# A softmax shift carried as a contraction row of the scores, a new order of the units, and fourteen images per loop turn

### Which function is being tuned?

```python
# h: (32, 384, 192), 256 image patches and 128 text tokens
# layer 0 attention: 12 heads of 16; the last 32 tokens see all 384 keys, the others the first 352
attn = softmax(q @ kv^T * 16 ** -0.5) @ layernorm(kv)
# layer 0 experts: 5 of width 256, top 2, all computed and weighted
# layer 1 attention: 6 heads of 32, low-rank q, k, v, rotary, causal
attn = softmax(q @ k^T * 32 ** -0.5 + causal_mask) @ v
# layer 1 experts: 8 of width 512, top 2, with a capacity per expert
```

### Which lines change?

In layer 0 a head's rows gain a slot: on the key side it holds ones, on the query side it holds zeros while the maxima are taken, and then the unit "shift" writes the negated maxima of that head into it. In layer 1 a row of ones is written once below the 96 rows of the keys, and the shift goes to the same row of the queries. ScalarE writes the shift rows one head at a time, from one partition to one partition, 384 wide. The products with pick are gone. The order is another string, and bodies hold 4 images, 14 images (two turns) and the last 3.

```diff
@@ -42,22 +42,25 @@
 PER_GROUP = (4, 2)
 NGROUP = (H0 // 4, H1 // 2)
 HEAD_ROWS = (64, 128)
-SCORE_ROWS = (3 * DH0 + 1, 3 * DH1)
+HEAD_PARTS = (P, 3 * DH1)
+PRODUCT_ROWS = (3 * DH0 + 2, 3 * DH1)
+SCORE_ROWS = (3 * DH0 + 2, 3 * DH1 + 1)
+SHIFT_ROW = (2 * DH0, 3 * DH1)
 
 
 
 ORDER_OF_ONE = ("yzzyyyzyxzzzyzyzzzxxzxxzxyxzxxyyzyyzyzxzzzxyzzzzzzxzxzyzxxyzzzxzzzzxzyxwzzzxzxzzxxzzzxxz"
                 "zzxxzxxyxxxzxzxyzxxxxyxxwxxxxzxxyxxxzzxxyxxxwzyxzxxxxzyywyxxxxxxxxxx")
-ORDER = ("zyzyyyzyxzzzyzzyzzxxzxzxyyzyzyyzxxxxyzxzzzxyzzzzzzxzxzyxzzwxyzzxzzzzxzyxzzxzzxzzxxzzxzxz"
...
+ORDER = ("zzyzxzzzzyzyzzyyzxxzxxyzzxyxzxyzxyyxzxyyyzyxzzzzzzxxxyzyzzxzzzzxzzzzxzyzxzzzxzzxxzzzxxyz"
...
 STREAM_OF_NORM = (0, 2, 2, 3)
 
 
 _COLS = {}
 _w = 0
-for _name, _n in (("ident", P), ("maskq", P), ("maskt", P), ("before", P), ("lat", 2 * NT), ("pos", D),
+for _name, _n in (("ident", P), ("maskq", P), ("maskt", P), ("before", P), ("lat", 4 * NT), ("pos", D),
                   ("cos0", NT * DH0), ("sin0", NT * DH0), ("cos1", NT * DH1), ("sin1", NT * DH1),
                   ("iota", E1), ("base", 2 * E1), ("drop", 2 * NT), ("own", B)):
     _COLS[_name] = slice(_w, _w + _n)
@@ -76,7 +79,7 @@
     c[:, _COLS["maskq"]] = np.where(p[None, :] <= p[:, None], 0.0, NEG)
     c[:, _COLS["maskt"]] = np.where(p[:, None] <= p[None, :], 0.0, NEG)
     late = (np.arange(NT)[None, :] * P + p[:, None]) >= CTX
-    c[:, _COLS["lat"]] = np.stack([~late, late * NEG], 2).reshape(P, -1)
+    c[:, _COLS["lat"]] = np.stack([0 * late, ~late, late | ~late, late * NEG], 2).reshape(P, -1)
     c[:, _COLS["before"]] = p[:, None] < p[None, :]
     ids = np.arange(D, dtype=np.float32)
     angle = p.astype(np.float32)[:, None] / np.power(
@@ -145,7 +148,7 @@
 
     reps = range(len(active))
     todo = {s: iter([(r, *unit) for r in reps for unit in u]) for s, u in units().items()}
-    order = [(s, next(todo[s])) for s in (ORDER_OF_ONE if len(active) == 1 else ORDER)]
+    order = [(s, next(todo[s])) for s in ORDER * (len(active) // 2) + ORDER_OF_ONE * (len(active) % 2)]
     assert not any(list(u) for u in todo.values())
     return [unit for s, unit in order if s in active[unit[0]]]
 
@@ -284,8 +287,6 @@
         parts = [sb(f"parts{i}", [P, 2, 6 * P], F32R) for i in range(2)]
         heads_t = [sb(f"heads_t{k}", [P, 12, T], F32R) for k in range(2)]
         neg_max = [[sb(f"neg_max{k}_{i}", [P, NT, P]) for i in range(2)] for k in range(2)]
-        max_t = [sb(f"max_t{k}", [P, 2, T], F32R) for k in range(2)]
-        pick = sb("pick", [P, 2, P], F32R)
         identr = sb("identr", [P, P], F32R)
         probs = sb("probs", [P, NPROBS, max(PER_GROUP), T])
         v0 = sb("v0", [P, NT, H0, 32])
@@ -444,9 +445,9 @@
                 chain(dve.tensor_copy(identb[:], setup_cst[:, _COLS["ident"]]))
                 chain(dve.tensor_copy(identr[:], setup_cst[:, _COLS["ident"]]))
                 split_weights(0)
-                for i in range(2):
-                    chain(dve.tensor_tensor(pick[:, i, :], setup_cst[:, _COLS["ident"]][:, i:i + 1].to_broadcast([P, P]),
-                                            setup_cst[:, _COLS["ident"]][:, 64 + i:65 + i].to_broadcast([P, P]), ALU.add))
+                row = SHIFT_ROW[1]
+                chain(dve.tensor_copy(heads_t[1][row:row + 1, 6:12, :].rearrange("p b (t n) -> p (b t) n", n=P),
+                                      onesb[row:row + 1, :].unsqueeze(1).to_broadcast([1, 6 * NT, P])))
                 chain(dve.tensor_copy(maskq[:], setup_cst[:, _COLS["maskq"]]))
                 chain(dve.tensor_copy(maskt[:], setup_cst[:, _COLS["maskt"]]))
                 chain(dve.tensor_copy(before[:], setup_cst[:, _COLS["before"]]))
@@ -496,6 +497,7 @@
         vcen_ready, vsq_ready = sem("vcen_ready"), sem("vsq_ready")
         vvar_ready, vrstd_ready, v0_ready = sem("vvar_ready"), sem("vrstd_ready"), sem("v0_ready")
         applied = sem("applied")
+        shift_ready = sem("shift_ready")
         o_free = [sem(f"o_free{k}") for k in range(2)]
         dl_ready = [sem(f"dl_ready{k}") for k in range(2)]
         th_ready = [sem(f"th_ready{k}") for k in range(2)]
@@ -509,6 +511,9 @@
             order = schedule(active)
             nth = {s: [sum(s in on for on in active[:r]) for r in range(len(active) + 1)] for s in "wxyz"}
 
+            def first_z(r):
+                return isinstance(image_z, int) and image_z + r == 0
+
             def had(s, r):
                 return r > 0 and s in active[r - 1]
 
@@ -529,9 +534,21 @@
                 return parts[parts_of[r, "split"] % 2][:].rearrange("p s n -> p (s n)").rearrange("p (t n) -> p t n", t=NT)
 
             def part(r, k, t, side):
-                return parts[parts_of[r, "parts", k, t] % 2][:, side, :].rearrange("p (h w) -> p h w", h=HEADS[k]
-                                                                          )[:, :, 0:3 * DHS[k]].rearrange(
-                    "p h (a d) -> p h a d", a=3)
+                return parts[parts_of[r, "parts", k, t] % 2][:, side, :].rearrange("p (h w) -> p h w", h=HEADS[k])
+
+            def high_part(r, k, t, side):
+
+                dh, step = DHS[k], DHS[k] + (k == 0) * side
+                return part(r, k, t, side)[:, :, side * dh:side * dh + 2 * step].rearrange(
+                    "p h (a d) -> p h a d", d=step)[:, :, :, 0:dh]
+
+            def low_part(r, k, t, side):
+                at = (2 * DHS[k] + (k == 0)) * (1 - side)
+                return part(r, k, t, side)[:, :, at:at + DHS[k]]
+
+            def shift_column(k, i):
+
+                return (i % 2 * 64 + (1 - i // 2) * SHIFT_ROW[0], (SHIFT_ROW[1], 64)[i % 2])[k]
 
             def rotated(k, t, side):
                 return rope_a[:, t, side * D:(side + 1) * D].rearrange("p (h d) -> p h d", d=DHS[k])
@@ -591,7 +608,7 @@
                             pool.tensor_tensor(h[0][:, 2, :], segrow[:], tokrow[:], ALU.add).then_inc(emb_ready, 1)
                         elif what == "stats":
                             k, = at
-                            if k == 3 and had("z", r):
+                            if k == 3 and not first_z(r):
                                 pool.wait_ge(scattered, (image_z + r) * (16 * 2 * NT))
                             pool.wait_ge(var_ready[k], nth["wyyz"[k]][r] + 1)
                             pool.tensor_tensor(rstd[k][:], ve[k][:], pow_half[:, 0:NT], ALU.pow
@@ -609,12 +626,12 @@
                             pool.wait_ge(high_ready[k], 2 * turn)
                             if k == 0:
                                 spare = parts[parts_of[r, "parts", k, t] % 2][:].rearrange(
-                                    "p s (h w) -> p s h w", w=64)[:, :, :, 3 * DH0:3 * DH0 + 1]
-                                pool.tensor_copy(spare, c("lat", 2)[:, t, :].unsqueeze(2).unsqueeze(3).to_broadcast(
-                                    [P, 2, H0, 1])).then_inc(low_ready[k], 1)
+                                    "p s (h w) -> p s h w", w=64)[:, :, :, SHIFT_ROW[0]:3 * DH0 + 2:DH0 + 1]
+                                pool.tensor_copy(spare, c("lat", 4)[:, t, :].rearrange(
+                                    "p (i w) -> p i w", i=2).unsqueeze(2).to_broadcast([P, 2, H0, 2])).then_inc(low_ready[k], 1)
                             for side in range(2):
-                                pool.tensor_tensor(part(r, k, t, side)[:, :, 2 - side, :], rotated(k, t, side),
-                                                   part(r, k, t, side)[:, :, 0, :].bitcast(F32), ALU.subtract
+                                high = high_part(r, k, t, side)[:, :, 0, :].bitcast(F32)
+                                pool.tensor_tensor(low_part(r, k, t, side), rotated(k, t, side), high, ALU.subtract
                                                    ).then_inc(low_ready[k], 1)
                         elif what == "split":
                             pool.wait_ge(split_high, 2 * nth["y"][r] + 2)
@@ -643,9 +660,9 @@
                                         xs_dram,
                                         bass.IndirectOffsetOnAxis(ap=slot_i[:, 2 * t + k:2 * t + k + 1], axis=0),
                                         xn[3][:, t, :], None).then_inc(scattered, 16)
-                    if nth["z"][-1]:
-                        last = max(r for r, on in enumerate(active) if "z" in on)
-                        pool.wait_ge(scattered, (image_z + last + 1) * (16 * 2 * NT))
+                    if not isinstance(image_z, int) or image_z + len(active) < B:
+                        return
+                    pool.wait_ge(scattered, B * (16 * 2 * NT))
 
                 @block.scalar
                 def _(act):
@@ -702,19 +719,25 @@
                             act.wait_ge(rope_ready[k], nth["xz"[k]][r] * NT + t + 1)
                             buffer_free(what, k, t)
                             for side in range(2):
-                                high = part(r, k, t, side)[:, :, 0:2, :] if side == 0 else part(r, k, t, side)[:, :, 0:3:2, :]
```

(67 more changed lines are left out.)

### What did one profiled run look like?

One profiled execution on the slowest core, in us unless ns is written; L12 is line 12 of the kernel. 1 busy time (PEld: TensorE's weight loads), 2 busy tenths in 40 slices (PEclk: granted clock), 3 DMA queues, 4 the chain that ended last, 5 costly groups with the idle time before them and its releaser, 6 DMA issues. The chain is left out here.

```text
span 4840.9 us, 80369 instructions
## 1 busy us (share of the span) xinstructions
PE 4457.6 (92%) x28434; PEld 3465.4 (72%) x28434; DVE 2780.4 (57%) x8056; ACT 2289.5 (47%) x4730; POOL 1669.7 (34%) x1799
## 2 busy tenths in 40 slices
PE   3799999999999999999999999999899879999999
PEld 1566666667666766666666666666666669999999
DVE  4466666666666666565766576666666433333333
ACT  1354555545555555555555555545454323333333
POOL 2123332323333323233323232333332125555555
PEclk8699999999999999999999999999999889999999
DMA  8700000000000000000000000000000022222221
GB/s 140 101 5 11 14 10 10 10 10 10 10 10 10 10 10 12 9 12 10 10 10 10 10 12 8 13 10 10 10 15 8 8 62 47 48 75 72 72 63 21
DMA packets 159009, 122.49 MB, mean 25 GB/s; under 512 B 63807, under 2 KB 150358, under 8 KB 158614
## 3 DMA queue, kind: packets, MB, share of 16 engines
q1 hardware_dynamic: 123990, 80.18, 8.0%
q0 software_dynamic: 34624, 36.92, 2.9%
HBM read 76.74 MB, written 74.58 MB: 31 GB/s over the span
## 5 line engine op out<-in xcount | busy, mean ns | idle before, releaser
L725 ACT ACTIVATE probs<-bank_a 128x384 f32<-128x384 f32 (+2 forms) x1728 | 691.6, 452 | 760.7 <-PE bank_a L823 490.5
L1071 DVE TENSOR_REDUCE neg_max<-bank_v 128x1 f32<-128x352 f32 (+3 forms) x1728 | 777.5, 491 | 224.6 <-PE bank_v L796 146.5
L597 POOL TENSOR_TENSOR rstd<-ve,pow_half 128x3 f32<-128x3 f32 x128 | 111.4, 870 | 1463.5 <-DVE ve L1010 1463.2
L796 PE MATMUL bank_v<-heads_t 49*128 49x352 f32 (+4 forms) x1728 | 405.2, 406 | 65.2 <-DVE neg_max L1071 53.9
L842 PE MATMUL bank_o<-probs,v 128*32 128x384 f32 (+3 forms) x3456 | 450.9, 492 | 2.4 <-ACT probs L725 0.2
L819 PE MATMUL bank_a<-heads_t 49*128 49x384 f32 (+3 forms) x1728 | 406.0, 399 | 34.6 <-ACT probs L725 32.8
L796 PEld LDWEIGHTS bank_v<-heads_t 49*128 49x128 f32 (+1 forms) x1728 | 211.1, 192 | 278.8 <-DVE neg_max L1071 112.0
L642 POOL DMA_INDIRECT xs_dram<-xn_z,slot_i x192 | 187.8, 978 | 559.4 <-DVE slot_i L1143 510.6
L950 PE MATMUL bank_a<-ffn_x,w_ffn 128*128 128x384 f32 x1600 | 374.6, 366 | 0.0
L950 PE MATMUL bank_v<-ffn_x,w_ffn 128*128 128x384 f32 x1600 | 350.8, 350 | 4.9 <-DVE hid L1216 4.9
L959 PE MATMUL bank_v<-w_down,hid 128*128 128x192 f32 x1920 | 352.3, 334 | 0.5 <-DVE hid L1216 0.4
(11 more groups left out here) (230 smaller groups left out, 8989.3 us busy)
## 6 DMA issues: line engine op xcount, KB each, us to landing
xs_dram<-zeros SPq DMA_DIRECT2D x29, 780.0 KB, 21.8
rows<-xs_dram SPq DMA_DIRECT2D x232, 96.0 KB
out_tokens<-h_z SPq DMA_DIRECT2D x32, 288.0 KB, 2.3
rows<-xs_dram SPq DMA_DIRECT2D x232, 33.5 KB
raw<-in_w SPq DMA_DIRECT2D x8, 512.0 KB, 4.0
raw<-in_w SPq DMA_DIRECT2D x16, 256.0 KB, 5.2
sofar<-out_tokens,token POOLq DMA_INDIRECT x232
out_tokens<-res,token POOLq DMA_INDIRECT x232, 2.3
```

Of the source, the lines that this page charges most:

```text
L725: act.activation(probs[:, n % NPROBS, i, lo:T], empty("score", k, g, kt, i)[:, lo:T], ACT.Exp, scale=DHS[k] ** -0.5).then_inc(a_free, 1)
L796: mm = pe.matmul(bank[:, 0:keys], heads_t[k][r:r + rows, b, tile[t]], heads_t[k][r:r + rows, 6 + b, 0:keys], start=True, stop=(k == 0))
L1071: dve.tensor_reduce(neg_max[k][g % 2][:, t, at:at + 1], bank[:, 0:keys], AX.X, ALU.max, negate=True).then_inc(v_free, 1)
```

### How long did it take before?

| | |
|---|---|
| time, median of 3 | 4848.54 us (4846.68 to 4851.86) |
| the profiled execution | 4842.64 us, its span 4840.9 us |
| TensorE matmul busy | 4457.6 us (92%) |
| TensorE weight load busy | 3465.4 us (72%) |
| VectorE busy | 2780.4 us (57%) |
| ScalarE busy | 2289.5 us (47%) |
| GpSimd busy | 1669.7 us (34%) |
| mean granted TensorE clock | 0.933 of full |

### Faster or slower?

Faster: a run takes 3.0% less time than it did.

The changed kernel takes 4704.01 us (median of 8, 4690.73 to 4715.6) against 4847.63 us of the kernel before in the same comparison: ratio 0.9702, interval 0.9687 to 0.9716, so 144 us less. The direction was forecast, but the median is 104 us above the 4600 us forecast and 4 us above the upper end of the range. The profiled execution has a span of 4706.9 us. Of one experiment, the changed kernel with the old order, two of ten executions took 7178.67 and 16119.39 us, far outside the rest, and no trace shows why; its ratio goes by the other eight, whose median is 4826.62 us.

What follows compares the result with a forecast made beforehand. TensorE was taken to set the pace, busy 225.90 us of a loop turn of about 240. Products 185 plus seams 125 less 60 for copies and waits gave 250 us less: 4600 us, 8 times in 10 between 4490 and 4700.

Steps and rivals of the forecast that it cites:

- The products, 185 us by the ends of two pairs in the timeline: Second product of every score on TensorE, removed: about 104 us in layer 0 at 0.18 us a pair, 80 in layer 1.
- 11.6 us in the sum: The forecast 185 us for the removed score products, divided by 16, as the saving per loop turn of two images.
- The seams, 125 us for 14 of them: Fourteen of 17 seams between bodies, in the loop and at the ends, vanish: about 125 us less.
- the price of 9 us a seam: Over 10 us of idle TensorE around a seam, counted 9 us net since the next image needs the last one's result.
- The copies and the waits they uncover, 60 us: 18 narrow ScalarE copies an image replace 6, and a shorter TensorE surfaces waits for ScalarE and VectorE: 60 us taken off.
- The order, counted as neutral: The new order string was counted as worth nothing; fitting the streams worse was part of the slower case, about 4900 us.

### Why the direction was right and the size wrong

The forecast was 250 us less, of which 185 for the products with pick that are taken out, 125 for the seams between bodies, less 60 for the added copies and waits, with the new order at nothing; measured were 144 us less. Most of the miss is the seams: they gave 48 us, 77 less than forecast. Differences below go by each kernel's ratio to the kernel before timed beside it, times 4848 us, and are good to some 10 to 20 us. What the clock costs is put at (1 - granted clock) x time, half of the time at half clock, an estimate that holds where TensorE sets the pace.

The main cause of the gain that there is: the products with pick are gone under an order made for that. The kernel with the new order and the products took 4883.69 us; with the shift in the contraction row instead it took 4744.36 us, both with two images a turn. That is a step from ratio 1.008 to 0.9801, 135 us, and as the 12 added copies cost 55 us (the changed kernel with 6 copies took 4645.94 us), the products themselves are worth about 190 us there. Long bodies add 48 us, from 4744.36 to 4704.01 us. From the kernel before the account is: the new order +39, the products -190, the copies +55, the long bodies -48, together -144 us. Set against the forecast, the products with the new order gave 190 - 39 = 151 us in place of 185, 34 less; with the 77 of the seams and 5 back from the copies this is the miss of 106 us. The price of the copies is taken in the kernel with long bodies and used here as if it were the same with short ones; that was not measured by itself.

**The products, 185 us by the ends of two pairs in the timeline.** The size was nearly right at equal clock: under the old order two images took 216 us without the products and 226 us with them, both at a clock of 0.95, so 10 us against 11.6 us in the sum, or 160 us in all. That the account has 190 us is in part luck and no second proof: it is measured from a program that the new order had slowed by 39 us, and 44 us of the 135 us step go with the clock (a median of 0.924 over the executions with the products and 0.931 without, by (1 - clock) x time). To count end to end, and not the 345 us of the busy columns, was the right reading.

**The seams, 125 us for 14 of them.** This is the step that failed most: the price of 9 us a seam. Long bodies gave 36 us in the kernel before (4808.16 us with the long bodies alone) and 48 us in the changed one, about 3 us a seam. I read 10 us of idle TensorE around a seam, took off 1 us for the dependence of one pair of images on the last, and called the rest the seam's. With the barrier gone, the joint of two pairs of images inside a long body still shows 4.9 us idle in 60, where it was about 10 us with it, the longest wait being 1.88 us for the attention output that VectorE writes, and it comes at every joint. Two images gain 5.1 us, not 9. Then the loop seam that remains is longer: 15.7 us without TensorE work in the loop of 14 images against about 8 us; spread over its seven pairs it is 2.2 us for every two images. The clock gained nothing: 0.94 before, and 0.93 in the changed kernel.

**The copies and the waits they uncover, 60 us.** The number was met, at 55 us, but by a different content. The 60 us were for the copies and for the waits that a shorter TensorE uncovers; the 55 us are the copies alone, and those other waits are inside the terms of the products and the order, where no run separates them. The 12 added copies take 5.8 us of ScalarE an image, and the kernel takes 1.7 us an image more, though ScalarE is busy for little over half of the span; about 18 of the 55 us go with the clock (0.931 with 6 copies, 0.928 with 18).

**The order, counted as neutral.** Wrong, and it depends on the program. In the old program the new string costs 39 us, in the new program it gives 131 us: the changed kernel with the old string took 4838.36 us, 13 us less than the kernel before. So the product term and the order term cannot be told apart, and I had treated the first as if it were there under any order.

**What eats the products' time under the old order is TensorE's clock, in good part.** With only the products taken out the kernel took 4816.94 us, 36 us less instead of 185. The clock has two levels, full and half (1.2 GHz). Turns of identical work took 214 us at a granted clock of 0.97 and 230 us at 0.89. At half clock are 2 x 0.11 x 230 = 51 us of the one and 2 x 0.03 x 214 = 13 us of the other; half of the 38 us between them is 19 us, and the turns are 16 us apart. By the Trainium skill, page "TensorE: Matmul & The Clock Gate", section "Terms", the penalty of time at a reduced clock is that time times one less the ratio of the clock. That is the 19 us, and the 16 us measured come near it. Over the whole execution the median clock was 0.908 against 0.932; by the same estimate 114 us are lost, which brings the 160 us of the products down to some 46 us, and 36 us (19 to 54) were measured.

Where the clock fell in a slow turn of that kernel, TensorE had been 89 to 93% busy, in small waits for a VectorE that was 80 to 91% busy; it then stayed at half for 31 us of nearly full work, in a fast turn, at the same work, for 10 us, and in a turn of the kernel before for 17 us. What makes it stay is not shown. That taking out the products lowers the clock rests, for the old order, on two kernels without them (both 0.91 from 400 to 3400 us) against two with them (0.94 with either length of body). Under the new order it is the other way round: 0.92 with the products, 0.93 and 0.94 without. Nor is it the number of small waits: from 400 to 3400 us TensorE waited 65 times for the maxima and 43 times for the exponentials in the kernel with only the products out, and 108 and 93 times in the changed kernel, whose clock is higher. In these runs the clock goes with the pairing of order and lengths. Which of the moved units in the new string keeps it at 0.93 to 0.94 was not tried. And the clock is not all: the changed kernel with the old order has 103 us of idle TensorE in a loop turn against 89.

### What carries over to other kernels?

When a change takes work from the engine that sets the pace, its worth depends on the order of the rest: time it under an order made for the new lengths, and time that order alone too, or the gain is put down to the wrong part. Before counting the idle time around a barrier as its price, ask what the next piece of work would wait for without it, and how long the barriers that stay become. And look at the granted clock before and after, turn by turn: removed work can come back as half clock.

### What did the runs show of the hardware that was not expected?

- A copy by ScalarE of one partition takes a mean of 482 to 483 ns for 384 elements in four kernels, and one of 128 partitions 489 to 493 ns in the four others (the transposed maxima). The number of partitions costs nearly nothing, so one wide copy became four narrow ones at four times the price.
- The same 1324 matmuls took 214 to 230 us in turns of one execution, with the granted clock from 0.97 to 0.89; the executions of the two kernels without the products and with the old order scatter by 59 us (seven) and 54 us (eight), those of the other experiments by 3 to 19 us (four each), those of the kernel before beside them by 19 us (sixteen). The fastest of the seven, 4766.79 us, had a clock of 0.927, the slowest two, at 4825 us, 0.905.
- Where a body of 14 images goes back to its start, 14.9 to 15.7 us pass without TensorE work (four kernels), and for more than 10 us of it no engine shows any; with bodies of 2 images it is 7 to 9 us. The passage from the loop straight on to the last body has 11.5 to 12.3 us in the long kernels. The Trainium skill, page "Runtime: NRT & Kernel Launch", section "Instruction fetch mechanics", says that a taken branch to code outside the pages at hand has to wait for a fetch; the longer seam would agree with it, but the bodies of 2 images jump back too, the passage without a jump back is nearly as long, and no run here separates the fetch from the barrier and the clearing of semaphores.
